# Order of the first steps in two cross attentions of a two-layer decoder, and where their constants are waited for

### Which function is being tuned?

```python
Q = (q @ Wq + bq).reshape(Bc, Tq, H, HD).transpose(0, 2, 1, 3)
KV = (kv @ Wkv + bkv).reshape(Bc, Tk, 2, H, HD).transpose(2, 0, 3, 1, 4)
K, V = (KV[0], KV[1])
attn = jnp.einsum('bhqd,bhkd->bhqk', Q, K) * scale
attn = jnp.where(key_padding_mask[:, None, None, :], -jnp.inf, attn)
attn = jax.nn.softmax(attn, axis=-1)
out = jnp.einsum('bhqk,bhkd->bhqd', attn, V)
out = out.transpose(0, 2, 1, 3).reshape(Bc, Tq, Dm)
x = _layernorm(x + out @ Wo + bo, axis=-1)
```

### What does the change do?

TensorE waits at its start only for the identity matrix (cst 2) and no longer for the eight VectorE constants; ScalarE waits for these in keys, ahead of the first bias use. In walk, the second x block is turned between the largest steps of groups 0 and 1, the mask behind group 0, and the context's values come in groups 2 and 3. The four projections of block 1 leave the largest steps: the first two stand behind turn_max, the other two behind the first scores. No operation is added or removed.

```diff
--- before.py
+++ after.py
@@ -963,6 +963,7 @@
                     last.then_inc(sems["k"], 1)
             w.inc("k", NQ)
             if w.on("scalar"):
+                w.eng.wait_ge(sems["cstv"], 8)
                 for c in range(NQ):
                     w.wait("k", c + 1)
                     w.eng.activation(kF[:, c, :], psS[:, c, 0:B * TK], ACT.Identity, bias=bks[:, c:c + 1])\
@@ -1316,18 +1317,22 @@
                 turn_x(w, 0, half)
             for c in range(NQ):
                 queries(w, 0, c)
-            for half in range(2):
-                turn_x(w, 1, half)
-            if mask is not None:
-                turn_mask(w)
             for c in range(NQ):
                 for tt in range(4):
                     largest(w, 0, c, tt)
-                    if c < 2 and tt == 1:
-                        context_values(w, c)
+                    if tt == 1:
+                        if c < 2:
+                            turn_x(w, 1, c)
+                        else:
+                            context_values(w, c - 2)
+                if c == 0 and mask is not None:
+                    turn_mask(w)
+            turn_max(w, 0)
+            for c in range(2):
                 queries(w, 1, c)
-            turn_max(w, 0)
             scores(w, 0, 0)
+            for c in range(2, NQ):
+                queries(w, 1, c)
             for n in range(NB):
                 block_of(w, n)
             if hall is not None:
@@ -1399,13 +1404,11 @@
             eng.dma_start(wo[:, :, :], w_o.rearrange("(a p) o -> p a o", p=P)).then_inc(sems["wo"], 16)
             eng.dma_start(bo[:, :], b_o.partition_broadcast(P)).then_inc(sems["wo"], 16)
             eng.preload_act_table(ACT.Exp)
-            eng.wait_ge(sems["cstv"], 8)
             walk(Writer(nc, eng, "scalar", sems))
 
         @block.tensor
         def _(eng):
-            eng.wait_ge(sems["cst"], 6)
-            eng.wait_ge(sems["cstv"], 8)
+            eng.wait_ge(sems["cst"], 2)
             walk(Writer(nc, eng, "tensor", sems))
```

### What did one profiled run look like?

The page is one execution under the profiler, slowest core; times in us unless marked ns, Lnnn a source line. Parts: engine busy times, 40 slices in busy tenths (PEclk is TensorE's granted clock), DMA queues, the critical chain, the costliest instruction groups (busy, mean ns, idle before and its releaser), DMA issues. The chain is left out here.

```text
span 3089.6 us, 41550 instructions
## 1 busy us (share of the span) xinstructions
PE 2725.4 (88%) x11761; PEld 1693.9 (55%) x11761; DVE 1650.3 (53%) x3283; ACT 1176.2 (38%) x1638; POOL 1675.6 (54%) x1418
## 2 busy tenths in 40 slices
PE   7999999999999999999999868862997488588696
PEld 5666666666666666666665433432996244334254
DVE  5565656566565656656566445660112555367853
ACT  3444444444444444444443325430111334244334
POOL 2666667676666666666676712217775412222343
PEclk9999999999999999999999889985998599799898
DMA  4323333323333332333333120024885200000143
GB/s 134 74 69 74 81 76 81 73 70 71 73 81 76 81 73 69 72 73 81 76 82 74 31 85 2 2 69 148 254 246 175 55 0 1 29 2 9 30 134 92
DMA packets 151413, 238.04 MB, mean 77 GB/s; under 512 B 30198, under 2 KB 75550, under 8 KB 151326
## 3 DMA queue, kind: packets, MB, share of 16 engines
q1 hardware_dynamic: 126510, 166.81, 21.8%
q0 software_dynamic: 20864, 64.06, 6.9%
q10 hardware_dynamic: 3952, 6.08, 0.6%
HBM read 89.52 MB, written 29.38 MB: 38 GB/s over the span
## 5 line engine op out<-in xcount | busy, mean ns | idle before, releaser
L636 POOL TENSOR_TENSOR a_total<-a_total,a_pr 128x1024 f32<-128x1024 f32 x384 | 911.8, 2374 | 70.0 <-ACT a_pr L620 49.6
L567 DVE TENSOR_REDUCE a_nmax<-a_psX 128x1 f32<-128x512 f32 x1024 | 693.7, 687 | 150.6 <-PE a_psX L562 147.9
L620 ACT ACTIVATE a_pr<-a_psS 128x1024 f32<-128x1024 f32 x512 | 524.7, 1026 | 653.3 <-PE a_psS L608 647.5
L648 PE MATMUL a_psO<-a_pr,a_vd 128*64 128x512 f32 x2048 | 481.8, 602 | 0.0
L636 POOL TENSOR_TENSOR a_total<-a_pr 128x1024 f32<-128x1024 f32 x64 | 152.8, 2388 | 511.3 <-ACT a_pr L620 511.3
L562 PE MATMUL a_psX<-a_kA,a_qA 128*128 128x512 f32 x1024 | 413.1, 404 | 8.5 <-DMA a_kA<-a_klo 5.1
L608 PE MATMUL a_psS<-a_qA,a_kA 128*128 128x512 f32 x1024 | 347.2, 420 | 1.6 <-DVE a_nT L583 1.4
L608 PE MATMUL a_psS<-a_qB,a_kB 128*128 128x512 f32 x1024 | 320.5, 394 | 1.4 <-DVE a_qB L591 1.4
L648 PEld LDWEIGHTS a_psO<-a_pr,a_vd 128*64 128x64 f32 x2048 | 129.9, 136 | 248.6 <-issue 212.1
L608 PEld LDWEIGHTS a_psS<-a_qA,a_kA 128*128 128x128 f32 x1024 | 184.5, 189 | 124.0 <-issue 90.1
L562 PEld LDWEIGHTS a_psX<-a_kA,a_qA 128*128 128x128 f32 x1024 | 192.1, 188 | 91.7 <-DVE a_nmax L567 16.4
(11 more groups left out here) (365 smaller groups left out, 4203.2 us busy)
## 6 DMA issues: line engine op xcount, KB each, us to landing
a_qA<-a_qhi SPq DMA_DIRECT2D x256, 128.0 KB, 2.3
a_kA<-a_khi SPq DMA_DIRECT2D x128, 128.0 KB, 2.3
a_kA<-a_klo SPq DMA_DIRECT2D x128, 128.0 KB, 2.3
a_kB<-a_khi SPq DMA_DIRECT2D x128, 128.0 KB, 2.3
a_qB<-a_qlo SPq DMA_DIRECT2D x128, 128.0 KB, 2.3
a_vd<-a_vg SPq DMA_DIRECT2D x128, 128.0 KB, 2.3
sorted_in<-g_zero SPq DMA_DIRECT2D x4, 1280.0 KB
e_xg<-sorted_in SPq DMA_DIRECT2D x40, 128.0 KB, 4.3
```

The costliest lines, as they stand in the source:

```text
L567: w.eng.tensor_reduce(nmax[:, half, u:u + 1], psX[:, half, :], AX.X, ALU.max, negate=True)\
L620: w.eng.activation(pr[:, n, :], psS[:, half, :, :].rearrange("p a b -> p (a b)"), ACT.Exp, scale=SCALE)\
L636: w.eng.tensor_tensor(total[:, buf, :], first, pr[:, n, :], ALU.add).then_inc(sems["ad"], 1)
L648: last = w.eng.matmul(psO[q * HD:(q + 1) * HD, :], vd[:, b, kc, :], pr[:, n, q * 512:(q + 1) * 512], start=kc == 0, stop=kc == KC - 1)
```

### How long did it take before?

| what | value |
|---|---|
| time, median of 3 | 3109.31 us (3105.02 to 3110.63) |
| time of the profiled execution | 3091.26 us |
| its span | 3089.6 us |
| PE busy | 2725.4 us (88%) |
| DVE busy | 1650.3 us (53%) |
| ACT busy | 1176.2 us (38%) |
| POOL busy | 1675.6 us (54%) |
| mean granted clock | 0.944 |
| first cross attention begins | 1783.8 us |
| second cross attention begins | 2654.4 us |

### Faster or slower?

The edit hardly moved the run time (-0.46%).

The changed kernel takes 3087.38 us, the median of eight runs (3078.61 to 3095.62). The kernel before, run beside it, has a median of 3101.08 us over eight (3096.02 to 3110.63), the first three among them. The ratio is 0.9954, with a 95% interval of 0.9938 to 0.9970: the change saves about 14 us. The forecast time was 3096 us with 3088 to 3104 as its range.

A forecast was written before the change was run, and what follows sets the result against it. PE's in-order program, with one wait at a time exposed, was taken to bound the roughly 50 us openings. 2 x (2.6 + 3.4) + 1.5 = 13.5 us, 13 kept, gave 3096 us, range 3088 to 3104.

The forecast's parts named there:

- The constants: Openings of both cross attentions: keys no longer wait behind the last bias operation, only for weight and bias transfers; 2.6 us each.
- The row's transfer: Idle gap in each opening: two projections fill it, two follow the first scores; 6.5 - 3.1 = 3.4 us net each.
- The clock behind the gap: Score products after the row's transfer: filled gap lifts the 0.50 clock; 1 us each, less in the second, 1.5 summed.
- That any shift there reaches the end: Blocks behind both openings keep their order, so any shift in the openings reaches the kernel's end; no separate size.
- The strongest way to the other side: Three-bank round trip paces largest steps, late projections stall behind exp, the rest drifts: 3117 us; slower overall given 0.02.

### Why was the prediction wrong: the saving was right, the level it was taken from was not?

**The main cause of the outcome.** The change shortens the openings of the two cross attentions: TensorE no longer stands behind the bias constants, and projections that stood ahead of the row maxima's transfer now run while TensorE would wait for it. In one profile of each kernel the second scores came 5.8 and 7.9 us earlier, 13.7 us together, and the full time fell by about 14 us (ratio 0.9954, 0.9938 to 0.9970; in a later session 0.9969, 0.9954 to 0.9983, about 10 us). Done alone, the later waits on the constants gave 0.9985 (about 4.7 us) and the new order of the steps 0.9974 (about 8.1 us), which adds up to 12.7 us. The forecast saving of 13 us lies inside both intervals; that it came within 1 us of the first is partly luck.

**The step that failed: the level of the kernel before.** The forecast subtracted 13 us from 3109.31 us, a median of three runs within 3105 to 3111 us, and set a range 8 us to either side of 3096. The kernel before measured 3101.08 us once there were eight runs, 8.2 us lower, later 3100.07 us over 35 runs spread from 3088.26 to 3107.92, and last 3097.44 us over 18. From 3101.08 the same 13 us lead to 3088.1, against 3087.38 measured, 0.6 us under the range's lower end. The profile of before had given a sign: its own execution took 3091.26 us, 14 us below the lowest of the three timed runs. A range for the time has to hold this spread of the level beside the uncertainty of the saving.

**The constants, forecast at 2.6 us in each attention: right, a little less in the second.** In the first attention the key products came 2.6 us behind the landing of the mask before and 0.02 us after; in the second they came 8.20 us behind the first issue before and 5.81 us after, 2.4 us (7.98 and 6.10, 1.9 us, in the second profiles). There the wait that ended last was for the turned context and not, as forecast, for the weights and biases: the keys began 0.5 to 0.6 us behind VectorE's first operation on what had landed. The timed 4.7 us (0.9 to 8) of the later waits alone fits 5.2. What a single profile shows of it depends on the landing, which came 7.7 to 10.3 us behind the first issue in the profiles of the first attention, and on the clock at the keys: from the first key product to the first x transposes it took 5.78 us at a mean clock of 0.73 and 6.66 at 0.63 in two profiles of the kernel before, and 6.85 at 0.61 in both of the changed one.

**The row's transfer, forecast at 6.5 us gained ahead of it and 3.1 us lost behind the first scores, by moving four projections: right, a little small.** The stretch from the first x transposes to the end of the row maxima's transposes shrank by 6.8 and 7.0 us. The second scores moved away from the first by 2.2 us; as the higher clock freed 0.9 us there, the two late projections cost 3.1 us. Net 3.8 us for each opening, against 3.4 forecast. The forecast's own figures (18.7 us down to 12, second scores from 4.1 us behind the first to about 7) give 6.7 less 2.9, which is 3.8 as well; the 6.5 and 3.1 were set down a little off them. From the first largest step to the row maxima's transposes it took 12.05 us in the first attention, 12 forecast, but not because VectorE's reductions alone set the pace: VectorE was busy for 7.43 us of it and TensorE for 9.59. The two late projections delayed the second scores without a long stall on ScalarE.

**The clock behind the gap, forecast at 1.5 us in all: 0.9 us in each opening, but not seen in the full time.** In the kernel before with nothing added but four needless products in the gap, the eight score products took 1.10 us and not 2.00, at a granted clock of 1.00 and not 0.50, and the second scores came 0.9 us earlier in both attentions. The full time showed no gain from it (ratio 1.0007, 0.9995 to 1.0019), so that this term reaches the end is not shown.

**That any shift there reaches the end: not so in one execution.** The first profiles put the second scores 5.8 and 7.9 us earlier but the ends of the two stages only 3.5 and 0.6 us. Of the 7.3 us missing in the second attention most goes with falls of TensorE's granted clock that were shorter or absent in the profile before: 3.0 us in block 0, and 3.2 us in block 6 (27.3 us at 0.90 before, 30.4 at 0.77 after; 28.3 and 29.1 in the second profiles). In block 0 of the second attention TensorE waits 2.54 or 2.55 us for a VectorE reduction, in every kernel without needless products there. The clock was 1.00 through that block in the first profile of the kernel before (22.0 us) and 0.81 on average in the second profile of the same kernel (26.4 us); six of the seven profiles of kernels with this wait had the fall. With two needless products in that wait the changed kernel had no fall and its block took 22.0 us where 25.0 and 26.6 had been. The Trainium skill, page "TensorE: Matmul & The Clock Gate", section "What's actually happening", says that the count of slow products at the start of one and the same kernel varies from run to run. No run here shows that of a kernel's start; block 0 above shows that a fall in the middle of a kernel can differ between executions too.

**What stays open.** The openings gain some 14 us, the two timed sessions say 14 and 10, and two profiled executions of each kernel have the two stages together 9.0 us shorter on average (559.4 to 550.4 us). Whether the changed kernel meets longer falls of the clock behind its openings, by a few us, can't be told from two executions each: block 0 of the first attention took 25.2 and 25.3 us before and 26.7 us twice after, but 23.7 us with the new order alone. Unchanged stages differ by as much: the expert MLP, with the same instructions, took 247.1 to 257.0 us over eight profiles.

**The strongest way to the other side**, largest steps paced by the round trip through the three banks and projections stalled behind the exp, for 3117 us, did not occur as a loss: TensorE did wait for banks there, but 2.4 us in all within the 12 us, and the second scores came 6.3 us behind the first, not later than the 7 forecast.

### What carries over to other kernels?

Work that doesn't depend on a transfer belongs into the gap that the transfer leaves, and constants should be waited for at their first use: here both gave what the rows said, to within about 0.7 us for each term in each opening. When the effect is 0.4% of a time whose single executions spread over 0.6%, write the forecast as a saving, and build the range of the time from the spread of the level as well; a profiled execution that lies outside the timed runs is a warning. Before explaining a stage that gained less than its steps, profile the same kernel twice. Needless products that keep TensorE busy pay only where the wait is surely as long every time: three of them in a wait of 1.1 us cost 1.27 us in each block.

### What did the runs show of the hardware?

An idle stretch of TensorE of the same length, 2.54 us, was followed by a granted clock of 1.00 in one execution and by a fall in the next, of the same program; score products took 1.10 us at the upper level (2.4 GHz) and 2.00 us at the lower (1.2 GHz), and the block with such a fall was 3.0 to 4.6 us longer than the one without. The issue of one 512 KB transfer on SyncE's queue took 0.41 us in five of the eight profiles of the first attention and 1.3 to 1.6 us in three, and in those three the last of the small transfers landed 0.5 to 2.4 us later than in the first profile of before (8.0 us); in one profile with a 0.41 us issue it landed 0.7 us later as well, behind an issue of its own of 1.39 us.
